# A layer's second expert choice gathered into slots of its own and added by VectorE

**Profile.** The page is one execution under the profiler, slowest core; times in us unless marked ns, Lnnn a source line. Parts: engine busy times, 40 slices in busy tenths (PEclk is TensorE's granted clock), DMA queues, the critical chain, the costliest instruction groups (busy, mean ns, idle before and its releaser), DMA issues.

```text
span 492.0 us, 8775 instructions
## 1 busy us (share of the span) xinstructions
PE 412.6 (84%) x2000; PEld 290.2 (59%) x2005; DVE 345.1 (70%) x931; ACT 241.9 (49%) x604; POOL 284.1 (58%) x275
## 2 busy tenths in 40 slices
PE   3985188977579999889999999999997968999930
PEld 2431033433234374679999999999985844788820
DVE  2957899999999989835556554444458859466652
ACT  2267366765475544535655555455542643444510
POOL 5104776767576610277777776887778002776273
PEclk9976589999999999799999999999998988899985
DMA  7987889990010010856666666676552794477354
GB/s 181 228 178 141 153 266 340 337 334 2 1 43 0 1 45 0 232 154 186 183 191 186 182 183 187 135 143 160 180 174 76 204 313 124 132 199 187 116 153 142
DMA packets 77990, 78.36 MB, mean 159 GB/s; under 512 B 11102, under 2 KB 72888, under 8 KB 77944
## 3 DMA queue, kind: packets, MB, share of 16 engines
q1 hardware_dynamic: 68056, 53.46, 37.8%
q0 software_dynamic: 9888, 24.37, 20.4%
HBM read 45.34 MB, written 32.46 MB: 158 GB/s over the span
## 4 chain that ended last, share of the span: by engine, by line
PE 49%; DVE 11%; issue 5%; DMA 4%; POOL 2%; POOLq 1%; ACT 1%; DVEq 0%; SPq 0%; ACTq 0%
PE bank L1465 10%; PE bank L1499 7%; PE bank L1500 7%; PE bank L1469 5%; PE bank L1455 5%; PE bank L1481 4%; PE bank L1503 2%; DMA xg<-xn_rows,tok_of 2%; DVE slot_hot L1931 2%; DVE prod L1652 2%; PE bank L1175 2%; DVE state L1644 2%; PE bank L1326 1%; PE bank L1311 1%; POOL inflow L779 1%
## 5 line engine op out<-in xcount | busy, mean ns | idle before, releaser
L779 POOL TENSOR_TENSOR inflow<-du,b_sb 128x512 f32<-128x512 f32 x64 | 79.9, 1271 | 32.2 <-ACT b_sb L931 27.3
L835 POOL DMA_INDIRECT xg<-xn_rows,tok_of x80 | 76.2, 953 | 37.6 <-issue 21.5
L1965 DVE TENSOR_SCALAR yt<-bank,wcol 128x256 f32<-128x256 f32 x110 | 53.0, 482 | 44.5 <-PE bank L1500 42.8
L1644 DVE TENSOR_TENSOR_SCAN state<-bank,inflow 128x512 f32<-128x512 f32 x64 | 74.7, 1205 | 2.2 <-POOL inflow L779 2.2
L1078 ACT ACTIVATE hidT<-bank,b1T 88x128 f32<-88x128 f32 x158 | 49.1, 358 | 39.0 <-PE bank L1481 37.1
L1069 ACT COPY xgT<-bank 128x256 f32<-128x256 f32 x110 | 40.9, 372 | 47.7 <-PE bank L1455 47.4
L1175 PE MATMUL bank<-prod,ident 128*128 128x512 f32 x128 | 63.3, 619 | 0.5 <-DVE prod L1652 0.5
L1465 PE MATMUL bank<-w,xgT 128*128 x316 | 60.2, 313 | 0.0
L935 ACT ACTIVATE bank<-delta,a_neg 128x510 f32<-128x510 f32 x64 | 44.0, 690 | 30.4 <-DVE state L1644 30.0
L1499 PE MATMUL bank<-w,hidT 88*128 x158 | 47.5, 382 | 0.0
L1465 PEld LDWEIGHTS bank<-w,xgT 128*128 128x128 f32 x316 | 47.3, 190 | 0.1
(11 more groups left out here) (267 smaller groups left out, 785.9 us busy)
## 6 DMA issues: line engine op xcount, KB each, us to landing
y_rows<-yt SPq DMA_DIRECT2D x110, 128.0 KB
y_rows<-ctxT SPq DMA_DIRECT2D x26, 512.0 KB, 7.0
w<-in_L_ffn_rw SPq DMA_DIRECT2D x8, 1408.0 KB, 10.4
wgu<-in_L_ffn_Wg SPq DMA_DIRECT2D x4, 512.0 KB, 8.0
wgu<-in_L_ffn_Wu SPq DMA_DIRECT2D x4, 512.0 KB, 7.4
wd<-in_L_ffn_Wd SPq DMA_DIRECT2D x2, 1024.0 KB, 8.6
xn_rows<-xn SPq DMA_DIRECT2D x12, 128.0 KB, 3.7
xg<-xn_rows,tok_of POOLq DMA_INDIRECT x80
```

The source lines that it names most:

```text
L779: pool.tensor_tensor(inflow[:, slot, h], du[:, h, cols(p)], b_sb[:, slot], ALU.mult).then_inc(s.inflow_made, 1)
L835: pool.indirect_dma_start(ring_slot(ly, t), None, ly.rows, bass.IndirectOffsetOnAxis(ap=tok_of[:, t:t + 1], axis=0)).then_inc(lp.gathered[ ...
L1644: dve.tensor_tensor_scan(state[:, h], bank[:, DECAY_BANK[h]], inflow[:, slot, h], 0.0, ALU.mult, ALU.add).then_inc(s.scanned, 1)
L1965: dve.tensor_scalar(yt[:, t % R, :], bank[:, 6 + t % 2, 0:DM], wcol[:, t % 4:t % 4 + 1], None, ALU.mult).then_inc(lp.y_made, 1)
```

**Starting point.**

| what | value |
|---|---|
| time, median of 3 runs | 492.08 us (491.65 to 493.74) |
| the profiled execution's own time | 493.94 us |
| span of the profile | 492.0 us |
| TensorE busy | 412.6 us (84%) |
| VectorE busy | 345.1 us (70%) |
| ScalarE busy | 241.9 us (49%) |
| GpSimd busy | 284.1 us (58%) |
| share of TensorE in the chain that ended last | 49% |
| share of VectorE in that chain | 11% |

**Reference program.**

```python
x = x + tanh(g_xattn[0]) * mamba(ctx, layernorm(x))
# layer 0 MoE: every token's 6 best of 32 experts, weighted, plus 2 shared experts
topk_p, topk_i = top_k(softmax(flat @ router_w + router_b), 6)
routed = sum over e of gates[:, e] * (relu(flat @ w1[e] + b1[e]) @ w2[e] + b2[e])
x = x + tanh(g_ffn[0]) * (shared + routed)
x = x + tanh(g_xattn[1]) * attention(layernorm(x), ctx)
x = x + tanh(g_ffn[1]) * moe1(layernorm(x))
```

**Change tried.** Choice 1 is no longer accumulated into xs by its gathers. It is gathered plainly into eight new slots (spare) and added by VectorE in one operation over all eight blocks, behind the last tile and ahead of choice 2. DIRECT, the number of choices that accumulate, goes from 2 to 1. The slots lie over tensors that are dead by then (context, attention weights, shared experts' weights), and the eighth slot of choice 2 lies there too. The slots of choice 5 come in another order, and a plain gather waits for its own slot rather than for the latest slot of its choice.

```diff
-    DIRECT = 2
+    DIRECT = 1
+    SPARE = 14
...
-        ctxT = sb("ctxT", [P, B, TAPS - 1 + L])
+        r0 = ExitStack()
+        ctxT = sb("ctxT", [P, B, TAPS - 1 + L], on=r0)
+        wq = sb("wq", [P, P], on=r0)
...
+        sw2 = sb("sw2", [HH + 1, NSH, 2, DM], on=r0)
+        r0.close()
+        spare = sb("spare", [P, SPARE, DM])
...
             if ly.i == 0:
-                return {2: late + extra[1:], 3: main[0:NT], 4: main[NT:2 * NT],
-                        5: main[2 * NT:] + middle + extra[:1]}[k]
+                return {1: free[0:NT], 2: late + free[NT:NT + 1], 3: main[0:NT], 4: main[NT:2 * NT],
+                        5: middle[1:] + [xg_extra[:, 0, :]] + main[2 * NT:] + middle[:1]}[k]
...
+        def slot_freed(ly, j, k):
+
+            n = ring_slot_of(ly, j, k)
+            return ly.done + max(t for t in range(ly.tiles) if t % RINGS[ly.i] == n) + 1
...
                 pool.wait_ge(route.last_made, 2 * ly.i + 2)
+                pool.wait_ge(lp.filled, 16 * FILLS)
...
                             t = choice_fetch(ly, j, k)
-                            if j == 0:
-                                pool.wait_ge(lp.hid_made, slots_freed(ly, k))
+                            if ring_slot_of(ly, j, k) is not None:
+                                pool.wait_ge(lp.hid_made, slot_freed(ly, j, k))
...
-                    add_choices(layers[0], 2, 0, NT - 1, 0)
-                    add_choices(layers[0], 2, NT - 1, NT, 1)
-                    add_choices(layers[0], 3, 0, NT, 2)
-                    add_choices(layers[0], 4, 0, NT, 3)
+                    add_choices(layers[0], 1, 0, NT, 0)
+                    add_choices(layers[0], 2, 0, NT - 1, 1)
+                    add_choices(layers[0], 2, NT - 1, NT, 2)
+                    add_choices(layers[0], 3, 0, NT, 3)
+                    add_choices(layers[0], 4, 0, NT, 4)
```

More of the change, by code:

```diff
@@ L284, in flamingo_two_layer_kernel @@
         xs = sb("xs", [P, NT, DM])
-        ctxT = sb("ctxT", [P, B, TAPS - 1 + L])
+        r0 = ExitStack()
+        ctxT = sb("ctxT", [P, B, TAPS - 1 + L], on=r0)
+        wq = sb("wq", [P, P], on=r0)
+        wk = sb("wk", [P, P], on=r0)
+        wqkT = sb("wqkT", [P, 2, P], on=r0)
+        wr_rows = sb("wr_rows", [E1, DM], on=r0)
+        sw1 = sb("sw1", [P, NSH * 2, H0], on=r0)
+        b1_rows = sb("b1_rows", [E0, H0], on=r0)
+        sw2 = sb("sw2", [HH + 1, NSH, 2, DM], on=r0)
+        r0.close()
+        spare = sb("spare", [P, SPARE, DM])
+        sb("spare_rest", [P, 128])
         hg_moe = sb("hg_moe", [P, 2])
@@ L293, in flamingo_two_layer_kernel @@
         g_mean = sb("g_mean", [P, 1])
-        wq = sb("wq", [P, P])
-        wk = sb("wk", [P, P])
-        wqkT = sb("wqkT", [P, 2, P])
         bqk = sb("bqk", [P, 2])
@@ L300, in flamingo_two_layer_kernel @@
         router1 = sb("router1", [P, 2, E1])
-        wr_rows = sb("wr_rows", [E1, DM])
         rbias1 = sb("rbias1", [P, E1])
-        sw1 = sb("sw1", [P, NSH * 2, H0])
-        b1_rows = sb("b1_rows", [E0, H0])
         b1T = sb("b1T", [HH, 2, E0])
         sb1 = sb("sb1", [HH, NSH, 2])
-        sw2 = sb("sw2", [HH + 1, NSH, 2, DM])
         swg = sb("swg", [P, 2, H1])
@@ L509, in choice_slots, with ring_slot_of @@
             middle = [xg_mid[:, n, 0:DM] for n in range(MID)]
-            extra = [xg_extra[:, n, :] for n in range(2)]
             late = [xg_late[:, n, 0:DM] for n in range(LATE)]
+            free = [spare[:, n, :] for n in range(SPARE)]
             if ly.i == 0:
-                return {2: late + extra[1:], 3: main[0:NT], 4: main[NT:2 * NT],
-                        5: main[2 * NT:] + middle + extra[:1]}[k]
[L515 to L521, removed]
+                return {1: free[0:NT], 2: late + free[NT:NT + 1], 3: main[0:NT], 4: main[NT:2 * NT],
+                        5: middle[1:] + [xg_extra[:, 0, :]] + main[2 * NT:] + middle[:1]}[k]
+            return (main[NT:2 * NT], main[2 * NT:] + middle + [xg_extra[:, 0, :]])[k]
+        def ring_slot_of(ly, j, k):
+            late, middle = MAIN + MID, MAIN
             if ly.i == 0:
-                used = {2: [*late], 3: range(NT), 4: range(NT, 2 * NT), 5: [*range(2 * NT, MAIN), *middle]}[k]
-            else:
-                used = (range(NT, 2 * NT), [*range(2 * NT, MAIN), *middle])[k]
-            return ly.done + max(last[n] for n in used) + 1
+                used = {1: [None] * NT, 2: [*range(late, late + LATE), None], 3: [*range(NT)], 4: [*range(NT, 2 * NT)],
+                        5: [*range(middle + 1, middle + MID), None, *range(2 * NT, MAIN), middle]}[k]
+            else:
+                used = ([*range(NT, 2 * NT)], [*range(2 * NT, MAIN + MID), None])[k]
+            return used[j]
+        def slot_freed(ly, j, k):
+            n = ring_slot_of(ly, j, k)
+            return ly.done + max(t for t in range(ly.tiles) if t % RINGS[ly.i] == n) + 1
         def choices_added(ly, n):
-            return (0, 4 + NT)[ly.i] + n
+            return (0, 5 + NT)[ly.i] + n
         def softmax_turned(t):
@@ L1373, in _ @@
                         if i < NT:
-                            pe.wait_ge(lp.added, choices_added(layers[0], 4 + i + 1))
+                            pe.wait_ge(lp.added, choices_added(layers[0], 5 + i + 1))
                             if i >= 2:
@@ L1804, in add_choices @@
                 else:
-                    first = NT if ly.i else (k - 3) * NT
-                    at = xg_late[:, :, 0:DM] if first < 0 else xg[:, first:first + NT, 0:DM]
+                    at = {1: spare[:, 0:NT, :], 2: xg_late[:, :, 0:DM], 3: xg[:, 0:NT, 0:DM]}.get(k, xg[:, NT:2 * NT, 0:DM])
                     dve.tensor_tensor(xs[:, j0:j1, :], xs[:, j0:j1, :], at, ALU.add).then_inc(lp.added, 1)
@@ L1812, in stage_step @@
                 if i < NT:
-                    add_choices(layers[0], K0 - 1, i, i + 1, 4 + i)
-                    dve.wait_ge(lp.added, choices_added(layers[0], 4 + i + 1))
+                    add_choices(layers[0], K0 - 1, i, i + 1, 5 + i)
+                    dve.wait_ge(lp.added, choices_added(layers[0], 5 + i + 1))
                     i_stats = norm_stats(i)
```

**Outcome.** New time over old: 1.0056, so slower.

The kernel with the change takes 496.34 us (median of 20 runs, 494.26 to 500.04). The kernel before, run again beside it, takes 493.47 us (median of 20 runs, 491.11 to 496.52). The ratio is 1.0056, with a 95% interval of 1.0037 to 1.0076: slower by 2.87 us in the medians.

A forecast was written before the change was run, and what follows sets the result against it. TensorE was taken to bound the expert loop, then VectorE's adds to hold up the attention stage. 492.1 us plus 2.3 us for the add and a little for TensorE's longer pause gave 494.5 us, between 492.5 and 496.0.

The forecast's parts named there:

- one more add of 2.3 us on VectorE: Behind layer 0's last tile: one added 128 x 2048 operation moves the first block's add from 374.3 to about 376.7 us.
- the GpSimd time saved lies under the loop: In layer 0's expert loop: eight plain gathers bring GpSimd to the third choice about 4.6 us sooner, hidden under the loop.
- the base, 492.1 us: Whole kernel before the change: the starting time, 492.1 us, to which the forecast added its terms.
- a little for a longer pause of TensorE: Before the attention stage: TensorE pauses longer, adding a little on top of 492.1 + 2.3 us to reach 494.5 us.
- about 1 us to be left for choice 5: Near the loop's end: gathers wait for the last tiles to be stored, leaving about 1 us of the 4.6 us lead.
- The strongest way to the other side: At the attention stage: second block's gather paces it, lands 4.6 us early, outweighs the add; near 491.0 us, no separate chance.

**Why the prediction was nearly right on the size, and where it was wrong.**

**What it said.** 494.5 us, 2.4 us over 492.1 us: one more add of 2.3 us on VectorE stands between the last tile of layer 0 and the attention stage, and the GpSimd time saved lies under the loop. Measured were 2.87 us (493.47 to 496.34 us), and 496.34 us lies above the range of 492.5 to 496.0 us. The mechanism held; the size of two terms of the sum did not: the base, 492.1 us, was 1.4 us low, and what follows the add, put at about 0.1 us for a longer pause of TensorE, measured 0.5 us.

**The main cause is the added VectorE operation, as it said.** One 128 x 2048 add of 2.29 us runs after the last tile and in front of the first block that the attention stage needs, and in the profiled executions the first block's add comes 2.39 us later for it. With the gathers and slots of the change in place and only one column of 256 added, the kernel took 493.78 us beside 493.62 us for the kernel before (0.9992, 0.9962 to 1.0022). With the add done twice it took 499.59 us (1.0123). With the same sum added block by block inside the expert loop it took 492.86 us (0.9988, 0.9956 to 1.002). The time from the last tile's scaling to the first write of an attention product follows the number of adds: 12.02 us with one column, 14.37 us with one add, 16.79 us with two; before the change it was 11.65 us. The Trainium skill, "VectorE: DVE Perf Modes", section on the TRN2 errata, gives for an fp32 tensor_tensor (N + 151) / 0.96 GHz, which is 2.29 us for N = 2048; the trace agrees with 2.29 us.

**The sum in the two profiled executions.** First block's add later against the last tile: 10.53 - 8.14 = 2.39 us. From that add to the first product's write: 3.84 instead of 3.51 us, 0.33 us. From there to layer 1's token list (419.76 after, 414.03 before): 36.35 instead of 36.18 us, 0.17 us. Together 2.89 us, and the medians differ by 2.87 us. So close a match is partly luck. It compares one execution of each kernel, and two stretches outside the sum differ as well: the one up to the last tile is 2.84 us longer after, the one behind layer 1's token list 0.93 us shorter. Most of that lies in the starts of the two expert loops, 2.49 us longer and 1.51 us shorter, each shorter where the granted clock was 1.00 and longer where it was 0.82 to 0.85.

**The term of the change that was mis-sized: "a little for a longer pause of TensorE".** The prediction had about 0.1 us there, without working it out; the last two terms of the sum are 0.5 us, of which 0.33 us stand right behind the pause and 0.17 us are spread over the next 36 us, with no cause shown. The windows of before (length, busy time of PE, PEld, DVE, ACT and POOL in us, then the granted clock, DMA share and GB/s) show the lower clock for about one step of the stage:

```profile
375.00:377.00 2.00, 1.98 (x10) 1.35 (x9) 0.59 (x3) 0.57 (x2) 1.39 (x3) 0.74 0.25 72
377.00:379.00 2.00, 2.00 (x9) 1.43 (x8) 1.90 (x8) 0.57 (x2) 1.47 (x2) 0.50 0.43 125
379.00:381.00 2.00, 1.93 (x12) 1.38 (x11) 1.86 (x8) 1.17 (x4) 1.62 (x2) 0.90 0.30 86
```

and those of after show it longer, and from the first transposes on:

```profile
379.00:381.00 2.00, 0.95 (x5) 0.76 (x6) 1.83 (x5) 0.22 (x1) 1.69 (x2) 0.50 0.06 23
381.00:383.00 2.00, 2.00 (x7) 1.54 (x6) 0.69 (x4) 0.34 (x2) 1.48 (x2) 0.50 0.41 127
383.00:385.00 2.00, 2.00 (x9) 1.54 (x8) 1.49 (x5) 0.86 (x3) 0.00 (x0) 0.50 0.22 66
385.00:387.00 2.00, 2.00 (x14) 1.53 (x13) 1.68 (x9) 1.22 (x4) 0.00 (x0) 0.95 0.38 99
```

A granted clock of 0.50 is 1.2 GHz and 1.00 is 2.4 GHz. TensorE had been idle for 5.90 us when the first block came. From its first transposes to the start of its first product it took 1.34 us (380.05 to 381.39) instead of 0.91 us (374.82 to 375.73 before); the product's own matmuls took 1.91 us, hardly more than the 1.87 us before, where they already ran in part at the lower clock. When TensorE was given filler matmuls up to 0.66 us before the first block, the clock stayed at 1.00, the product's matmuls took 1.13 us, and the stretch from the first add to the first write fell from 3.84 to 2.62 us. The other kernels tried point the same way, one execution each: after pauses of 3.35, 3.57, 3.79 and 8.32 us the product's matmuls took 1.42, 1.77, 1.92 and 1.92 us. The kernel before, with 3.51 us for that stretch, was already 0.89 us over 2.62 us, which is why only 0.33 us more show in the difference.

**The absolute time missed its range (492.5 to 496.0 us) mostly by its base.** 494.5 us was built on a median of 3 runs, 492.08 us; 20 runs gave 493.47 us. That is 1.4 of the 1.84 us by which 496.34 us lies above the forecast; on the later base the same sum would have come to 495.9 us. The kernel's single runs spread over 6 us (490.84 to 497.09 us for the kernel before), and a base of 3 runs deserved a wider range.

**A step that was wrong and did no harm: "about 1 us to be left for choice 5".** The plain gathers are shorter, so GpSimd reaches the later choices 4.6 us sooner, and the prediction let waits for the last tiles to be stored take most of that. The first gather of choice 5 started 3.72 us after the last tile's scaling before and 0.90 us ahead of it after, so the full 4.6 us were left. With choice 1 accumulated again, in the new layout and order, it started 3.72 us after the scaling once more: the lead is the plain gathers' own.

**The strongest way to the other side fell.** It held that the second block's gather paces the stage and that an early one pays for the add. The lead came in full and the wait of 1.38 us went, and the stage did not start sooner: VectorE had the adds to do, and then waited for TensorE's first product (1.68 us idle before 383.41). How little the lead buys is seen with the add out of the way: from the last tile's scaling to the first product's write it took 10.89 us with the add in the loop, against 11.61 us with both choices accumulated in the same layout. That is 0.7 us, and half of it, 0.35 us, is the first product's own matmuls (1.42 against 1.77 us), over which the granted clock was 0.75 and 0.60. The timed runs do not resolve it.

**The layout and the order of slots are not behind it.** With them kept and choice 1 accumulated again the kernel took 494.92 us (1.0021, 0.9993 to 1.005), with the same stretch at 11.61 us. That interval alone leaves room for up to 0.5%; the kernel with one column added has them too, and its interval ends at 1.0022.

**What to carry to other kernels.**

Work taken off an engine that runs under a loop was worth nothing here, because its replacement landed on the engine that everything waits for when the loop ends. Look at what that engine does between the last tile and the next stage, and add the new operation's length there. If the data are ready early, put the replacement inside the loop, in the idle gap of each iteration: eight adds of 0.41 us there cost nothing that the runs could show, one of 2.29 us behind it cost 2.4 us. And take the base of a forecast from as many runs as the spread asks for.

**What the runs showed that was not expected.**

**GpSimd's gathers stretch under VectorE's long adds.** In the kernel after a gather takes 0.95 us at 368.14, then 2.10 us at 370.64 and 2.65 us at 375.21, while VectorE adds two SBUF operands of 128 x 1792 or 128 x 2048; at 380.59, when the long adds are over, it takes 0.94 us again. The one at 370.64 ended at 372.74, 0.81 us behind the end of the first long add (369.64 + 2.29 = 371.93). The Trainium skill, "SBUF — State Buffer", section "Who interferes with whom", says that a VectorE instruction with two SBUF inputs contends with a GpSimd instruction that reads SBUF, and the trace agrees, if it is by reading the gather's row numbers (row_i, in SBUF) that GpSimd was held up, which no run here tests. The same section says of a probe that tensor_tensor did not stall a DMA, and infers a reason; for these indirect gathers the measurement decides, and GpSimd's part of them was held up.

**The chain of waits can name a bystander.** In the kernel after it reaches the first block's add, at 379.57, through a gather (start us, us, what):

```profile
375.21 4.34 DMA xg_extra<-y_rows,row_i
```

That gather, into xg_extra, fetches the fifth block of choice 5. It shares its semaphore with the first block's gather, whose fetch went out at 368.14. By the program the add needs only the first block's, and it started 0.10 us behind the last long add (374.75 + 4.72 = 379.47), as it did in the runs where the adds were shortened or doubled.

**TensorE's clock goes with much of the spread.** The same stretch at the start of layer 0's loop, from the token list to the first scaled tile, took 11.77 us before, 14.26 us after and 14.15 us with one column of the add, but 11.78 us in the kernel with the add done twice, whose gathers and slots are those of after. The granted clock from 205 to 222 us was 0.99, 0.82, 0.83 and 0.99 in that order. Over whole runs it is alike: of 29 runs of the kernel before, the 12 with a mean granted clock of 0.935 or more have a median of 492.7 us, and the 11 with less than 0.930 one of 494.6 us. What decides in which execution the clock falls was not tried.
